# Key and query rows in the order (d, part), another order of SyncE's DMAs, and maxima transposed in two halves

**Profiler page.** One profiled execution on the slowest core, in us unless ns is written; L12 is line 12 of the kernel. 1 busy time (PEld: TensorE's weight loads), 2 busy tenths in 40 slices (PEclk: granted clock), 3 DMA queues, 4 the chain that ended last, 5 costly groups with the idle time before them and its releaser, 6 DMA issues.

```text
span 392.3 us, 5724 instructions
## 1 busy us (share of the span) xinstructions
PE 264.6 (67%) x2084; PEld 202.6 (52%) x2084; DVE 167.1 (43%) x383; ACT 142.8 (36%) x270; POOL 90.7 (23%) x103
## 2 busy tenths in 40 slices
PE   2672683479557992799279938695689465887543
PEld 1672562258435881578166726584467343454432
DVE  0482373145415562556252644265357443452321
ACT  2231113144314451455144614253355233455320
POOL 6041030031105211351025020802070222025320
PEclk9998598569958897999686997899699976689975
DMA  6061351314133113231422242222132210000000
GB/s 173 8 215 68 117 195 56 114 64 149 56 116 128 66 56 138 88 126 58 139 78 73 97 129 86 99 84 91 78 105 89 97 77 12 3 24 7 28 2 27
DMA packets 25436, 33.49 MB, mean 85 GB/s; under 512 B 3640, under 2 KB 21824, under 8 KB 25408
## 3 DMA queue, kind: packets, MB, share of 16 engines
q1 hardware_dynamic: 23312, 30.76, 22.9%
q0 software_dynamic: 640, 2.10, 1.5%
q10 hardware_dynamic: 1456, 0.27, 0.4%
HBM read 18.16 MB, written 14.69 MB: 84 GB/s over the span
## 4 chain that ended last, share of the span: by engine, by line
DMA 35%; PE 32%; SPq 15%; issue 7%; DVE 5%; ACT 3%; ACTq 2%; POOL 0%; DVEq 0%
DMA k_rows<-k_spill 24%; DMA q_rows<-mt_sb 10%; PE ps_any L936 9%; SPq L292 9%; PE ps_any L884 7%; PE ps_any L890 5%; SPq L282 4%; PE ps_max L911 4%; PE ps_exp L924 3%; PE ps_any L1028 2%; ACTq L616 1%; SPq L320 1%; DVE x1t_lo L785 1%; DMA bqk_raw<-in_L_cond_bk 1%; ACT mt_sb L450 1%
## 5 line engine op out<-in xcount | busy, mean ns | idle before, releaser
L721 DVE TENSOR_REDUCE s_max<-ps_max 128x4 f32<-128x1024 f32 x64 | 78.2, 1222 | 125.3 <-PE ps_max L911 124.7
L458 ACT ACTIVATE pt<-ps_exp 128x1024 f32<-128x1024 f32 x64 | 65.6, 1025 | 139.9 <-PE ps_exp L924 139.4
L911 PE MATMUL ps_max<-k_rows,q_rows 49*128 49x256 f32 x256 | 37.2, 373 | 69.7 <-DMA k_rows<-k_spill 66.8
L911 PEld LDWEIGHTS ps_max<-k_rows,q_rows 49*128 49x128 f32 x256 | 22.8, 218 | 81.5 <-issue 73.8
L936 PE MATMUL ps_any<-pt,v_aug 128*32 128x256 f32 x512 | 45.2, 483 | 1.2 <-ACT pt L458 1.2
L924 PE MATMUL ps_exp<-q_rows,k_rows 51*128 51x256 f32 x256 | 31.0, 323 | 18.7 <-DMA q_rows<-mt_sb 18.7
L432 POOL TENSOR_TENSOR attn<-num,rden 128x256 f32<-128x256 f32 x16 | 9.6, 624 | 118.1 <-DVE rden L836 118.1
L384 POOL TENSOR_TENSOR vs_p<-v_self,p_self 128x256 f32<-128x256 f32 x16 | 9.6, 616 | 115.5 <-ACT p_self L535 115.5
L924 PEld LDWEIGHTS ps_exp<-q_rows,k_rows 51*128 51x128 f32 x256 | 23.5, 221 | 21.5 <-DMA q_rows<-mt_sb 20.5
L884 PE MATMUL ps_any<-st_hi,w_hi 128*128 128x256 f32 x64 | 20.9, 327 | 6.5 <-DVE st_lo L746 6.5
L936 PEld LDWEIGHTS ps_any<-pt,v_aug 128*32 128x32 f32 x512 | 15.6, 127 | 15.4 <-issue 9.3
(11 more groups left out here) (143 smaller groups left out, 589.7 us busy)
## 6 DMA issues: line engine op xcount, KB each, us to landing
q_rows<-q_spill SPq DMA_DIRECT2D x32, 192.0 KB
k_rows<-k_spill SPq DMA_DIRECT2D x32, 192.0 KB
q_spill<-q_hi SPq DMA_DIRECT2D x16, 256.0 KB, 2.5
k_spill<-k_hi SPq DMA_DIRECT2D x16, 256.0 KB, 2.9
s_sb<-in_fside_BxSxS SPq DMA_DIRECT2D x8, 256.0 KB, 15.1
x_sb<-in_x SPq DMA_DIRECT2D x8, 256.0 KB, 17.5
q_spill<-q_lo SPq DMA_DIRECT2D x8, 256.0 KB, 2.4
k_spill<-k_lo SPq DMA_DIRECT2D x8, 256.0 KB, 2.1
```

What stands on the lines that cost most here:

```text
L458: nc.scalar.activation(pt[:, j % 4].rearrange("p e t s -> p (e t s)"), ps_exp[:].rearrange("p e t s -> p (e t s)"), ACT.Exp).then_inc(p_re ...
L721: nc.vector.tensor_reduce(s_max[:, j // MJ, :, :, j % MJ].rearrange("p t e -> p e t"), ps_max[:], AX.X, ALU.max).then_inc(max_found, 1)
L911: last = pe.matmul(ps_max[:, e, half], q_rows[par][rows, j, P * half:P * half + P], k_rows[par][rows, j, :], start=True, stop=True)
```

**Old kernel.**

| | us |
|---|---|
| runs shown | 394.76, 395.34, 400.75 |
| their median | 395.34 |
| profiled execution, its own time | 394.12 |
| its span, first to last instruction | 392.3 |
| TensorE busy in the span | 264.6 (67%) |
| VectorE busy | 167.1 (43%) |
| ScalarE busy | 142.8 (36%) |
| GpSimd busy | 90.7 (23%) |
| mean granted TensorE clock | 0.832 of full speed |

**Task.**

```python
# layer 0: 16 heads of 16 features; seq1 = x, seq2 = side input
q = (seq2 + b_self) @ Wq + bq
k = concat([seq1 + b_prev, seq2 + b_self]) @ Wk + bk
v = concat([seq1, seq2]) @ Wv + bv
score_prev = where(mask, einsum('bhqd,bhkd->bhqk', q, k[:, :, :l1]) * SCALE, -inf)
score_self = (q * k[:, :, l1:]).sum(-1, keepdims=True) * SCALE
weights = softmax(concat([score_prev, score_self], -1))
attn = weights[..., :-1] @ v[:, :, :l1] + weights[..., -1:] * v[:, :, l1:]
x = x + attn @ Wo + bo
# layer 1: masked softmax pooling over positions
scores = tanh(x @ W1 + b1) @ v1
p = softmax(where(mask(kind), scores[:, None, :], -1e30))
x = x + einsum('bjl,bld->bjd', p, x) / cnt
```

**Change tried.**

`place` gives the 48 rows of a head the order (d, c) on both sides, for queries and keys alike, so the products do not change. SyncE's order in a period is another: the mask and the queries of group 0 are placed directly behind the query spill, with a wait for that spill, and ahead of the key spill. `max_to_rows` transposes each row half by itself, to 16 rows of 128 columns side by side, `mt_sb` becomes 16 rows of 256, and `place_max` needs two DMAs, one for each head, in pieces of 1 KB. The counts of `max_placed` are halved.

```diff
-        mt_sb = sb("mt_sb", [KB * 4 * MJ, NM, P])
+        mt_sb = sb("mt_sb", [4 * MJ, NM, S])
...
             def place(b, dram, rows, placed, g):
+
                 for e in range(2):
                     sp.dma_start(rows[64 * e:64 * e + ROWS, MJ * g:MJ * g + MJ].bitcast(F32),
-                                 dram[b % 2, g].rearrange("c (e d j) t -> e c d j t", e=2, d=DH)[e]
+                                 dram[b % 2, g].rearrange("c (e d j) t -> e d c j t", e=2, d=DH)[e]
                                  ).then_inc(placed[g], 16)
+
+            def place_mask(b, g):
+                mask = mask_dram[b].unsqueeze(0).unsqueeze(0).broadcast_to([2, MJ, S])
+                sp.dma_start(k_rows[b % 2][R_MASK:R_MASK + 65:64, MJ * g:MJ * g + MJ].bitcast(F32), mask
+                             ).then_inc(k_placed[g], 16)
+
+            def rows_free(b, g):
+
+                if live(b - 2):
+                    sp.wait_ge(scored, count(b - 2, PAIRS, MJ * (g + 1)))
+                elif g == 0:
+                    sp.wait_ge(rows_one, b % 2 + 1)
 
             def place_max(b, g):
 
                 sp.wait_ge(mt_copied, count(b, NM, g + 1))
                 for e in range(2):
-                    for t in range(KB):
-                        at = 4 * MJ * t + 2 * MJ * e
-                        sp.dma_start(q_rows[b % 2][64 * e + R_MAX:64 * e + R_MAX + 2, MJ * g:MJ * g + MJ,
-                                                   P * t:P * t + P].bitcast(F32),
-                                     mt_sb[at:at + 2 * MJ, g, :]).then_inc(max_placed[g], 16)
+                    sp.dma_start(q_rows[b % 2][64 * e + R_MAX:64 * e + R_MAX + 2, MJ * g:MJ * g + MJ, :].bitcast(F32),
+                                 mt_sb[2 * MJ * e:2 * MJ * e + 2 * MJ, g, :]).then_inc(max_placed[g], 16)
...
                     spill(nxt, q_hi, q_lo, q_hi_done, q_lo_done, (0, 1), 2, q_spill, q_spilled)
+                    rows_free(nxt, 0)
+                    if nxt == 0:
+                        sp.wait_ge(masks_stored, 16)
+                    place_mask(nxt, 0)
+                    sp.wait_ge(q_spilled, count(nxt, 48, 48))
+                    place(nxt, q_spill, q_rows[par], q_placed, 0)
                     spill(nxt, k_hi, k_lo, k_hi_done, k_lo_done, (0, 2), 1, k_spill, k_spilled)
                 if live(b):
                     place_max(b, 0)
                 if live(nxt):
...
+                    sp.wait_ge(k_spilled, count(nxt, 48, 48))
+                    place(nxt, k_spill, k_rows[par], k_placed, 0)
+                    rows_free(nxt, 1)
+                    place(nxt, q_spill, q_rows[par], q_placed, 1)
+                    place_mask(nxt, 1)
+                    place(nxt, k_spill, k_rows[par], k_placed, 1)
...
-                if (n := count(b, 64, 0)) is not None:
+                if (n := count(b, 32, 0)) is not None:
                     act.wait_ge(max_placed[g], n)
-                nc.scalar.activation(mt_sb[:, g, :], ps_any[0:KB * 4 * MJ, bank_free(f"MT{g}", t)[0], 0, 0:P],
+                nc.scalar.activation(mt_sb[:, g, :], ps_any[0:4 * MJ, bank_free(f"MT{g}", t)[0], 0, :],
                                      ACT.Copy).then_inc(mt_copied, 1)
...
-                pe.transpose(bank[0:KB * 4 * MJ, 0, 0:P], neg_max[:, g].rearrange("p t e c j -> p (t e c j)"),
-                             ident[:]).then_inc(mt_ready, 1)
+                for half in range(KB):
+                    last = pe.transpose(bank[0:4 * MJ, 0, P * half:P * half + P],
+                                        neg_max[:, g, half].rearrange("p e c j -> p (e c j)"), ident[:])
+                last.then_inc(mt_ready, 1)
```

More of the change, by code:

```diff
@@ L289, in place_max @@
                 for e in range(2):
-                    for t in range(KB):
-                        at = 4 * MJ * t + 2 * MJ * e
-                        sp.dma_start(q_rows[b % 2][64 * e + R_MAX:64 * e + R_MAX + 2, MJ * g:MJ * g + MJ,
-                                                   P * t:P * t + P].bitcast(F32),
-                                     mt_sb[at:at + 2 * MJ, g, :]).then_inc(max_placed[g], 16)
+                    sp.dma_start(q_rows[b % 2][64 * e + R_MAX:64 * e + R_MAX + 2, MJ * g:MJ * g + MJ, :].bitcast(F32),
+                                 mt_sb[2 * MJ * e:2 * MJ * e + 2 * MJ, g, :]).then_inc(max_placed[g], 16)
             def period(t):
                 b, nxt, prv = t, t + 1, t - 1
+                par = nxt % 2
                 load(t + 2)
@@ L917, in pair_for_exp @@
                 if j % MJ == 0:
-                    pe.wait_ge(max_placed[j // MJ], count(b, 64, 64))
+                    pe.wait_ge(max_placed[j // MJ], count(b, 32, 32))
                 if (n := count(b, PAIRS, j)) is not None:
```

**After the run.** Faster: a run takes 25.2% less time than it did.

The changed kernel took 296.64 us (median of 294.27, 295.05, 298.24 and 299.56) beside 395.58 us for the kernel before on the same chip: a ratio of 0.748, 95% interval 0.740 to 0.757. The profiled execution took 295.05 us, its span 293.3. The forecast was 284 us, range 271 to 306.

The account below looks back on a forecast made before the run. A transfer chain running round TensorE, with placements seemingly on three of sixteen DMA engines, sets the period. Stretches 34.1 + 16.5 + 22.5 + 139.5 + 66.9 = 279.5, made 282.5 as run median, plus 1.5: 284 us, range 271 to 306.

Parts of the forecast that it names:

- 1.3 us, the rate of the only rows in which all engines work: Two key placements, 384 KB, spread over sixteen DMA engines: 1.3 us at 306 GB/s, against 6.2 us as now.
- A landing time like a spill's 2.1 us: Key placements, after their transfer time, were taken to need 2.1 us to land, as a spill does.
- the 5 us to spare: Steady periods, worked out in t=3: keys land by about 181.5, TensorE runs dry at 186.6, so the key wait goes.
- 1.7 us of cover, so I charge nothing: SyncE's wait for query spills: placements end by about 170.3, high keys are ready at 172.01, so no cost.
- some 3 us: Head: high keys wait some 3 us behind the query placements; low keys go at about 28.2.
- TensorE had stood from 31.85: Head: TensorE idle from 31.85, keys landed at 34.1, so 2.2 us of wait stay and 42.7 becomes 34.1.
- SyncE is held: Rival: the new wait for q_spilled stops the key spills behind it; 15 us of hold give about 407 us; chance 0.01.
- Half of that back: t=0: of 19.4 us the first 6 are at low clock; half of that, 2.9, is regained, giving 16.5.
- less 5 for the clock: t=1: 5 us regained from 17.7 us at the low level, part of going from 38.4 to 22.5.
- the clock rival: TensorE's short waits keep the clock low, so half of some 30 us gain is lost: 299 us; chance 0.16.
- -1 us on a chain: Maxima in two halves: fewer SyncE issues against more transpose and copy work on the chain to q_rows<-mt_sb, net -1 us.
- Not spread: Rival: the 48 destination rows keep a placement on few engines, so the maxima's waits stay: 321 us; chance 0.05.

Follow-up runs that it names:

- e1: The kernel before with only the row order (d, part) put in, SyncE's order and the single transpose of maxima kept; 294.71 us, ratio 0.752.
- e2: The changed kernel with the old row order (part, d) put back, SyncE's new order and the halves kept; 365.18 us, ratio 0.922.
- e3: The changed kernel with the old row order, each placement issued as three DMAs of 16 rows, one per part; 298.58 us, ratio 0.760.
- e5: The changed kernel with SyncE's old order, keeping row order (d, part) and maxima in halves; 287.14 us, ratio 0.730.
- e10: A repeat of e5, the changed kernel with SyncE's old order; 290.73 us, ratio 0.736.
- e11: The changed kernel with SyncE's new order only from the fourth batch on, the old order before that; 289.53 us, ratio 0.735.
- e6: The changed kernel with the single transpose and four DMAs of maxima of before; 302.38 us, ratio 0.766.
- e8: The changed kernel with each placement issued as two DMAs of eight d each; 304.49 us in one run.

**Why the prediction was right, and where not.**

**Row order, engines: right.** Share 0.19 became 0.98, no key wait is left in t=1 to t=7 of the profile, and the steady part came out at 139.1 us for a forecast of 139.5, with TensorE busy for 26.9 us of each period where its floor was put at 27. e1 and e2 show that the rows' order does it, e3 and the steps of the semaphores that it does so by the number of engines a placement runs on. In "1.3 us, the rate of the only rows in which all engines work" the size was wrong: 393 KB at 184 GB/s are 2.1 us. "A landing time like a spill's 2.1 us" was wrong too: behind other traffic it is 3.3 us for low keys, 3.9 for query placements. In the steady periods both errors came out of the 5 us to spare, so they did no harm there: key placements are issued until 108.20 in t=2, land by some 112.1 at 3.9 us, and t=3 starts at 115.2.

**SyncE's order: the step that failed** is "1.7 us of cover, so I charge nothing". In t=2 it does no harm, but there is no cover: the high keys go at 101.39, 14.1 us after the period's start, where in e5, without the new order and at the same clock, it is 13.1. The low keys, which TensorE's wait hangs on, go 16.5 us after the start in both. In the head the same sum named the wait ("some 3 us") and put low keys at 28.2; they went at 28.85, 0.65 us later. The spill then took 4.1 us to land behind the placements, where 2.3 were counted, and where at most 2.4 pass in e10 (26.09 to 28.53) and 2.5 in e11: 1.8 us more than counted. From there to the keys' landing it took 4.7 us and not 3.6; this last part is not the order's, since it is 4.8 in e11. So the keys came at 37.6, not 34.1. "TensorE had stood from 31.85" failed too: at the low level it was ready only at 35.7, and even keys at 34.1 would have left 1.6 of the 3.6 us missing in the head. In t=1 no cover was left either: the low queries took 2.9 us to land, not 2.1, and the hold reached the maxima. The median landing of low keys over all batches shows the same cost: 2.1 us in e5, 3.3 in the changed kernel. It is the mechanism of "SyncE is held", which was priced only as a hold of 15 us in the steady periods.

**t=0 and t=1: the sums were too low.** e5 runs t=0 at clock 1.00 and takes 19.2 us, not 16.5; e10 runs t=1 at 1.00 and takes 23.9, not 22.5. Those 4.1 us are work and short waits that the long waits had covered. The rest of the 10.6 us goes with the low clock, 0.78 in t=0 and 0.86 in t=1: TensorE's busy time for the same work is 18.3 us against 15.0 in e5 (t=0), and 24.9 against 21.1 in e10 (t=1). "Half of that back" and "less 5 for the clock" assumed that the level returns; this is the clock rival, in the head and two periods of eight. In t=1 the level fell behind the maxima that SyncE's order made late; in t=0 it was low without that order too (0.83 in e11, 0.84 in e10).

**Maxima in halves: right in sign.** I took -1 us on a chain that no longer sets the end, and so no gain of its own. Measured are 0.016 to 0.022, 6 to 9 us, of which 2 to 5 before t=3 (118.9 to 115.2, 110.9 to 106.0 or 108.6) and none in the steady periods. In the last periods two waits for maxima are gone, which take 1.7 us in e1 and in e6; the tail varies too much between executions of one kernel (66.7 us in e5, 69.7 in e10) to say that the rest is there.

**Tail and constants: right.** 66.9 us as forecast; the maxima's waits there are gone. That it agrees to 0.1 us is luck, by the same spread of 66.7 to 69.7. The profiled run took 1.75 us over its span, and the median is 1.6 above that. The 1.5 us for short waits named ScalarE's copy of o_sb, and what grew is the wait for s_max, by 3.2. The top of the range is 306, where its own terms, 299 and 5, give 304; nothing hangs on that.

**"Not spread"** was priced at 321 and measures 365 (e2): it counted the waits that stay, not that eight slow placements a period fill the queue.

**What to carry to other kernels.**

A DMA share that stands at a simple fraction while transfers of one kind run, here 3/16, can be a sign of how they are divided; here another order of the same rows cost nothing and took a quarter off. A share at half can as well be the limit of the issuing queue, so count engines by another mark too. When a serial chain through DMAs is sped up, price each landing with what is queued around it, not by the median of a quiet one. A transfer moved ahead of the critical one is free only where time is to spare; look for the places where the same loop has none, its first batches.

**What the runs showed of the hardware.**

Placements of 48 rows moved 184 GB/s at a share of 0.98; a spill of 128 rows moved 284 at 0.80. Per share that is 188 against 355. The three engines of e2 moved 53 at 0.17, which is 20 GB/s for each (53 / (0.17 x 16)); with all sixteen at work it was 12 (184 / (0.98 x 16)). So five times the engines gave some three times the rate. A packet of 4 KB took 0.20 us in the stretch from 182 to 184 before, 0.21 in those of e3 and e8, and 0.34 in the one of the changed kernel.

The Trainium skill (SBUF — State Buffer, "Door 1: The DMA port swizzle (why [64,N] ≈ [32,N])") says that bandwidth goes by how many of sixteen ports the partitions of a transfer reach; by its formula 48 partitions of one half reach eight. The 188 beside 355 above agree with half. But the spill also goes the other way, from SBUF to DRAM, and in packets of 1 KB; no run here tried other partitions, so the cause is not shown.

The Trainium skill's rule cited in the prediction (DMA: Bandwidth & Descriptors, "Why a DMA increments its semaphore by 16 and not by 1") would give 3, 16 and 8 engines for before, after and e8. The shares 0.19, 0.98 and 0.46 agree, and so do the steps of the semaphores, 4, 16 and 9, which settle the doubt about the last.
